# A decoder's sink attention: the biases of its projections as a third TensorE product, and half of the heads exponentiated by ScalarE straight from PSUM

## The chip, the cores and the metric

One Trainium2 chip; the program runs on all 8 cores, each with 2 of the 16 sequences, with no exchange between cores. The metric is the device time of the slowest core in microseconds, of one execution of the whole program. A change is told from no change when it moves this time by more than about 1%.

## The reference

The program is a decoder of four layers with three sublayers each (attention, cross-attention or memory attention, feed-forward), each added to `x` after a layer norm. The change touches one of the twelve, the self-attention of the third layer (128 tokens a sequence, 32 query heads, 8 key heads, head size 64, float32):

```python
q = einsum('bqm,muh->bquh', x, Wq) + bq            # 256 -> 32 heads x 64
k = einsum('bkm,mvh->bkvh', x, Wk) + bk            # 256 -> 8 heads x 64
v = einsum('bkm,mvh->bkvh', x, Wv) + bv
q = interleaved_rope(q, cos, sin) * 64 ** -0.25
k = interleaved_rope(k, cos, sin) * 64 ** -0.25
scores = einsum('bquh,bkuh->buqk', q, repeat(k, 4))
combined = concatenate([scores, sinks per head], -1)      # one more logit a row, no value
probs = softmax(combined)[..., :-1]
out = einsum('buqk,bkuh->bquh', probs, repeat(v, 4))
y = einsum('bquh,uhm->bqm', out, Wo) + bo
```

The window mask of the reference (128) hides nothing at 128 tokens. The scale of the scores is 1/8 in all, and the kernel applies it in the exponential.

## The kernel before

Every sublayer writes one program for each engine, and the engines meet only at semaphores, with one barrier of all engines after every third sublayer (`PARTS`). Sink attention is the seventh sublayer, so it begins right behind such a barrier. Its weights were loaded during the sublayer before; those of the next ones are loaded while it runs (SyncE issues them at its start). An instruction waits in its engine's order: what stands behind it on the same engine waits too.

The work of `sink_attention` is laid out in 20 steps, and each engine goes through the same steps:

- **Pieces** (steps 0 to 11, number n). For each of the 2 sequences: k, v, q0, q1, q2, q3, each 128 tokens x 512 columns. TensorE makes a piece in one PSUM bank, with two contraction blocks in float32 (L2123; 4 matmul records a piece). Pieces alternate between two banks up to step 8 and use one bank from step 9 on. VectorE adds the bias (L2241 for v; L2245 for q and k, into the tile `raw`). For q and k it then makes three products for the rotation out of `raw` (L2252 with the cosines; L2255 and L2257 with the sines), GpSimd adds them (L2100), three steps later TensorE transposes the sum (L2132), and ScalarE copies the transpose out of PSUM (L2198).
- **Units** (u = 0 to 7, begun at steps 6, 7, 9, 10, 12, 13, 14, 15). A unit is 8 heads: 128 query tokens x 2 x 512 scores in two PSUM banks. TensorE makes the scores (L2143) once VectorE has moved those of the unit before out of the banks. VectorE takes the largest score of each head (L2266), the larger of that and the sink (L2270), the sink's difference (L2274), and the scores' difference into SBUF (L2276, two instructions of 512 columns; semaphore `moved`). ScalarE exponentiates the sinks (L2202) and all 1024 columns in SBUF (L2203). VectorE adds up the rows of 8 heads (L2228), adds the sink (L2231) and inverts (L2234); this `invert_total` of unit u stands on VectorE ahead of the largest scores of unit u+1. GpSimd multiplies by the inverse (L2106).
- **Two, three and four slots later** TensorE transposes the unit's probabilities (L2154), ScalarE copies them (L2191), TensorE multiplies with v (L2165) and ScalarE copies that (L2207), TensorE multiplies with the output weights (L2175). On ScalarE the copy of the probabilities of unit u-2 stands ahead of the exponentials of unit u; before it writes, it waits until TensorE has multiplied unit u-3 with v, because the buffer `pT` is single. On TensorE a step's order is: piece, transposes of the rotation, scores(u), transposes(u-2), product with v(u-3), output product(u-4).

The layer norm at the sublayer's start: VectorE (L267), TensorE transposes (L285), ScalarE copies to `xn_features` (L294, in `normalise`). At the end ScalarE and VectorE split the first expert weights of a later sublayer (L383, L390), and VectorE adds the result to `x` (L2223).

## Time and profile before

| | |
|---|---|
| time, median of 3 runs | 630.85 us (628.35 to 632.83) |
| profiled execution's own time | 629.97 us |
| its span on the slowest core (core 0) | 628.2 us |
| spans of the eight cores | 621.7 to 628.2 us |
| sink attention on core 0 | from 416.7 us to 512.4 us |
| busy, share of the span | TensorE 86%, VectorE 63%, ScalarE 52%, GpSimd 41% |
| granted TensorE clock, shares of full speed | core 0 0.935, core 4 (the fastest, 621.7 us) 0.947 |

The time is a little longer than the span because it includes what lies around the first and the last instruction. Shares of busy time are averages over twelve sublayers with different limits; those of one sublayer are in the rows below.

### The profile page before, as it was taken

What the parts mean: (1) busy time and instruction counts of PE and PEld (TensorE: products, weight loads), DVE (VectorE), ACT (ScalarE), POOL (GpSimd) and SP (SyncE); (2) the same over time, 40 slices, a digit from 0 to 9 for tenths busy, and PEclk for the clock granted to TensorE, in tenths of its full rate; (3) what the DMA queues carried; (4) which work ended last, traced back from release to release, by engine and by line L of the source; (5) the groups of instructions that cost most, each with busy time, mean ns of one, the idle gap of its engine ahead of it and who ended that gap; (6) DMA issues with size and microseconds to landing.
All of it is one profiled execution on the core that took longest, in us unless ns stands there. A gap on an engine that the chain in (4) does not pass through costs nothing. (4 is left out here: it accounts for less than half of the span.)

```text
span 628.2 us, 10514 instructions; the slowest of 8 cores (621.7 to 628.2 us)
## 1 busy us (share of the span) xinstructions
PE 541.4 (86%) x3680; PEld 447.6 (71%) x3680; DVE 395.5 (63%) x1043; ACT 326.5 (52%) x729; POOL 259.8 (41%) x233
## 2 busy tenths in 40 slices
PE   3999977898799789988969999869778888689997
PEld 2999974554699689984447888855445567469997
DVE  2578766899355356676876544237898845465554
ACT  4877733997664465533456664311233433336663
POOL 2556534011556254404695754203243311015884
PEclk9999997799899699999999998888779998579999
DMA  8970009200380660006000006605000039300000
GB/s 259 323 262 2 2 1 316 104 1 2 104 308 2 204 207 2 2 1 235 1 2 1 2 0 220 226 1 216 1 1 0 1 128 333 159 0 2 1 3 18
DMA packets 4084, 57.33 MB, mean 91 GB/s; under 512 B 576, under 2 KB 832, under 8 KB 1856
## 3 DMA queue, kind: packets, MB, share of 16 engines
q1 hardware_dynamic: 4032, 56.66, 26.5%
q8 instruction: 30, 0.49, 0.3%
q14 instruction: 22, 0.18, 0.1%
HBM read 56.40 MB, written 0.26 MB: 90 GB/s over the span
## 5 line engine op out<-in xcount | busy, mean ns | idle before, releaser
L390 POOL TENSOR_TENSOR exact_parts<-arena,exact_parts 128x768 fp32r<-128x768 f32 x36 | 66.5, 1849 | 31.0 <-PE bank L1205 23.7
L251 POOL TENSOR_TENSOR norm_sb<-norm_sb,half_sb 128x1 f32<-128x1 f32 x24 | 13.7, 580 | 92.5 <-DVE norm_sb L216 50.9
L383 ACT ACTIVATE exact_parts<-arena 128x768 fp32r<-128x768 f32 (+1 forms) x43 | 34.5, 823 | 30.3 <-PE bank L1205 24.9
L1170 PE MATMUL bank<-exact_parts 128*128 128x256 f32 x156 | 41.1, 285 | 0.0
L1171 PE MATMUL bank<-exact_parts 128*128 128x256 f32 x156 | 40.8, 283 | 0.0
L192 PE MATMUL bank<-const_sb 128*128 128x128 f32 x148 | 23.3, 320 | 15.5 <-PEq L2961 11.1
L1271 DVE TENSOR_TENSOR exact_parts<-bank,exact_parts 128x256 fp32r<-128x256 f32 x39 | 16.5, 424 | 30.9 <-ACT exact_parts L1231 30.8
L192 PEld LDWEIGHTS bank<-const_sb 128*128 128x128 f32 x148 | 22.9, 236 | 17.0 <-issue 11.8
L490 PE MATMUL bank<-exact_parts 128*128 128x256 f32 x96 | 26.6, 297 | 6.0 <-ACT exact_parts L589 6.0
L917 ACT ACTIVATE arena<-arena 128x256 f32<-128x256 f32 x64 | 29.0, 504 | 5.1 <-DVE arena L984 5.1
L1176 PE MATMUL bank<-exact_parts 128*128 128x256 f32 x156 | 31.4, 283 | 0.0
L2106 POOL TENSOR_TENSOR arena<-arena 128x1024 f32<-128x1024 f32 x8 | 15.2, 1900 | 36.1 <-DVE arena L2234 36.1
L1171 PEld LDWEIGHTS bank<-exact_parts 128*128 128x128 f32 x156 | 29.9, 192 | 0.0
L1170 PEld LDWEIGHTS bank<-exact_parts 128*128 128x128 f32 x156 | 29.9, 192 | 0.0
L456 POOL TENSOR_TENSOR exact_parts<-arena,exact_parts 128x512 fp32r<-128x512 f32 x16 | 23.4, 1466 | 11.2 <-ACT exact_parts L589 11.2
L1472 POOL TENSOR_TENSOR exact_parts<-arena,exact_parts 128x768 fp32r<-128x768 f32 x8 | 16.2, 2029 | 28.2 <-ACT exact_parts L1603 28.2
L2123 PE MATMUL bank<-arena,xn_features 128*128 128x512 f32 x48 | 27.1, 709 | 0.9 <-ACT xn_features L294 0.5
L849 PE MATMUL bank<-const_sb,arena 128*128 128x128 f32 x128 | 21.2, 296 | 6.6 <-ACT arena L910 5.5
L984 DVE CUSTOM_DVE_ANT_0 arena<-arena 128x256 f32<-128x256 f32 x64 | 26.7, 453 | 0.0
L491 PE MATMUL bank<-exact_parts 128*128 128x256 f32 x96 | 25.7, 288 | 0.0
L642 DVE TENSOR_TENSOR exact_parts<-arena,exact_parts 128x768 fp32r<-128x768 f32 x16 | 21.9, 1367 | 4.8 <-ACT exact_parts L589 4.8
L978 DVE TENSOR_TENSOR arena<-bank,arena 128x512 f32<-128x512 f32 x32 | 21.6, 678 | 4.7 <-PE bank L833 4.7
(404 smaller groups left out, 1845.1 us busy)
## 6 DMA issues: line engine op xcount, KB each, us to landing
arena<-in_w_L0a SPq DMA_DIRECT2D x7, 1280.0 KB, 22.5
arena<-in_w_L3late SPq DMA_DIRECT2D x1, 8064.0 KB, 27.7
arena<-in_w_L2a SPq DMA_DIRECT2D x1, 6800.0 KB, 24.8
arena<-in_w_L1a SPq DMA_DIRECT2D x1, 6280.0 KB, 23.0
arena<-in_w_L1x SPq DMA_DIRECT2D x1, 6272.0 KB, 22.6
arena<-in_w_L0f SPq DMA_DIRECT2D x1, 6088.0 KB, 23.4
arena<-in_w_L1f SPq DMA_DIRECT2D x1, 3608.0 KB, 13.8
arena<-in_w_L3f SPq DMA_DIRECT2D x1, 1552.0 KB, 14.1
```

The source lines that it names most:

```text
L192: core.nc.tensor.matmul(core.bank[1][:, D:D + P], core.ident, core.ident, start=True, stop=True)
L383: self.nc.scalar.activation(exact(self.high[:, i % self.slots, :]), self.chunk(i), ACT.Copy).then_inc(self.high_done, 1)
L390: on.tensor_tensor(exact(self.low[:, i % self.low_slots, :]), self.chunk(i), self.high[:, i % self.slots, :], ALU.subtract).then_inc(self. ...
L456: nc.gpsimd.tensor_tensor(low(r, part), pairs[:, r, lo:hi], wh[:, r % SLOTS, lo:hi], ALU.subtract).then_inc(wl_vo_done, 1)
L490: nc.tensor.matmul(bank, wide(high(h // 2, part))[:, i, k, :], xh[:, k, :], start=(k == 0), stop=False)
L491: nc.tensor.matmul(bank, wide(high(h // 2, part))[:, i, k, :], xl[:, k, :], start=False, stop=False)
L917: last = nc.scalar.activation(probs[:, u % SM, half * D:(half + 1) * D], sm[:, u % SM, half * D:(half + 1) * D], ACT.Exp, bias=peak_neg[:, ...
L984: last = nc.vector.tensor_tensor_reduce(out=part, in0=part, in1=fill[:, half * D:(half + 1) * D], scale=1.0, scalar=3e38, op0=ALU.add, op1 ...
L1170: nc.tensor.matmul(banks[n], high[:, n * KD + k, :], xh[:, k, :], start=(k == 0), stop=False)
L1171: nc.tensor.matmul(banks[n], high[:, n * KD + k, :], xl[:, k, :], start=False, stop=False)
L1176: last = nc.tensor.matmul(banks[n], low[:, n * KD + k, :], xh[:, k, :], start=False, stop=(k == KD - 1))
L2123: last = nc.tensor.matmul(piece_bank(n)[:, :], xcur[:, k, i * P:(i + 1) * P], rhs[:, k, :], start=(k == 0), stop=(k == KD - 1))
```

## The change

Three things change in `sink_attention`.

First, the biases. ScalarE writes the rounded bias rows of k, v and q (512, 512 and 2048 columns, 64 partitions) into `exact_parts` ahead of everything else that it does in the sublayer, the copies of the layer norm too; VectorE fills `all_rows` with 1/32 and, behind the layer norm, replaces 32 of the 64 partitions by what the rounding lost. TensorE adds a third product to each piece, 64 rows deep and 512 columns wide, in the rounded format. VectorE's two bias additions go, the rotation's products read the piece in PSUM, and its bank is free only when the last of the three has read it. ScalarE copies v out of PSUM.

Second, the softmax. VectorE makes the negated, scaled maximum `peak_neg` in one instruction. ScalarE exponentiates the first four heads of a unit straight from PSUM, one instruction a head, with that as bias and with the row sum as a second output. VectorE moves and sums only the other four; ScalarE exponentiates these when they are moved. The scores of the next unit wait for both.

Third, ScalarE's `round_select` moves from the sublayer's start to step 6, and ScalarE exponentiates the sinks last in a unit.

```diff
     def _(pe):
         n_tensor(pe)
+        pe.wait_ge(rows_set, 1)
...
                 for k in range(KD):
-                    last = nc.tensor.matmul(piece_bank(n)[:, :], xcur[:, k, i * P:(i + 1) * P], rhs[:, k, :],
-                                            start=(k == 0), stop=(k == KD - 1))
-                last.then_inc(piece_made, 1)
+                    nc.tensor.matmul(piece_bank(n)[:, :], xcur[:, k, i * P:(i + 1) * P], rhs[:, k, :], start=(k == 0), stop=False)
+                pe.wait_ge(bias_done, BIASES.index(kind[0]) + 1)
+                nc.tensor.matmul(piece_bank(n)[:, :], exact(all_rows[0:2 * ROWS, :]), exact(piece_bias(kind)),
+                                 start=False, stop=True).then_inc(piece_made, 1)
...
                 if u:
+                    pe.wait_ge(heads_done, u)
                     pe.wait_ge(moved, u)
...
     def _(act):
+        act.wait_ge(core.weights_loaded["L2a"], 16)
+        act.wait_ge(core.sublayer_done, s["n"])
+        for kind in BIASES:
+            lo, hi = bias_at[kind]
+            nc.scalar.activation(exact(bias_rows[0:2 * ROWS, lo:hi]), w["b" + kind][0:2 * ROWS, :], ACT.Copy).then_inc(bias_high_done, 1)
         n_scalar(act)
-        expert.round_select(act)
         for step in range(STEPS):
+            if step < NP and KINDS[step % NK] == "v":
+                i = step // NK
+                act.wait_ge(piece_made, step + 1)
+                nc.scalar.copy(v[:, i, :], piece_bank(step)[:, :]).then_inc(v_done, 1)
+            if step == SLOT[0]:
+                expert.round_select(act)
...
+                act.wait_ge(peak_done, u + 1)
+                if u >= SM:
+                    act.wait_ge(p_turned, u - SM + 1)
+                if u >= 2:
+                    act.wait_ge(p_done, u - 1)
+                for m in range(4):
+                    last = nc.scalar.activation(sm[:, u % SM, 0, m * P:(m + 1) * P], s_bank[0][:, m * P:(m + 1) * P], ACT.Exp,
+                                                bias=peak_neg[:, u % 2, m:m + 1], scale=0.125,
+                                                accum_out=total[:, u % 2, m:m + 1])
+                last.then_inc(heads_done, 1)
                 act.wait_ge(moved, u + 1)
-                nc.scalar.activation(sink_part[:, u % 2, :], sink_part[:, u % 2, :], ACT.Exp, scale=0.125)
-                nc.scalar.activation(sm[:, u % SM, :, :], sm[:, u % SM, :, :], ACT.Exp, scale=0.125).then_inc(exp_done, 1)
+                nc.scalar.activation(sm[:, u % SM, 1, :], sm[:, u % SM, 1, :], ACT.Exp).then_inc(exp_done, 1)
+                nc.scalar.activation(sink_part[:, u % 2, :], sink_part[:, u % 2, :], ACT.Exp).then_inc(sink_done, 1)
...
     def _(dve):
+        nc.vector.memset(all_rows[0:2 * ROWS, :], 1.0 / ROWS).then_inc(rows_set, 1)
         n_vector(dve)
...
+            nc.vector.tensor_tensor(exact(bias_rows[low_rows, lo:hi]), w["b" + kind][low_rows, :], bias_rows[low_rows, lo:hi],
+                                    ALU.subtract).then_inc(bias_done, 1)
...
-            nc.vector.tensor_reduce(total[:, u % 2, :], sm[:, u % SM, :, :].rearrange("p e (m d) -> p (e m) d", m=4),
-                                    AX, ALU.add).then_inc(summed, 1)
+            nc.vector.tensor_reduce(total[:, u % 2, 4:8], fours(sm[:, u % SM, 1, :]), AX, ALU.add).then_inc(summed, 1)
             dve.wait_ge(summed, u + 1)
+            dve.wait_ge(heads_done, u + 1)
+            dve.wait_ge(sink_done, u + 1)
...
-                    nc.vector.tensor_tensor(raw[:, r % 2, :], piece_bank(n)[:, :], bias, ALU.add).then_inc(piece_done, 1)
...
-                nc.vector.tensor_tensor(peak[:, u % 2, :], peak[:, u % 2, :], sink, ALU.max).then_inc(peak_done, 1)
+                nc.vector.scalar_tensor_tensor(out=peak_neg[:, u % 2, :], in0=peak[:, u % 2, :], scalar=-0.125,
+                                               in1=sinks_neg[:, eight], op0=ALU.mult, op1=ALU.min).then_inc(peak_done, 1)
...
-                nc.vector.tensor_tensor(sink_part[:, u % 2, :], sink, peak[:, u % 2, :], ALU.subtract)
-                for e in range(2):
-                    last = nc.vector.tensor_tensor(fours(sm[:, u % SM, e, :]), fours(s_bank[e][:, :]),
-                                                   peak[:, u % 2, 4 * e:4 * e + 4].unsqueeze(2).to_broadcast([P, 4, P]),
-                                                   ALU.subtract)
-                last.then_inc(moved, 1)
+                nc.vector.tensor_tensor(sink_part[:, u % 2, :], peak_neg[:, u % 2, :], w["sinks"][:, eight], ALU.add)
+                nc.vector.scalar_tensor_tensor(out=fours(sm[:, u % SM, 1, :]), in0=fours(s_bank[1][:, :]), scalar=0.125,
+                                               in1=peak_neg[:, u % 2, 4:8].unsqueeze(2).to_broadcast([P, 4, P]),
+                                               op0=ALU.mult, op1=ALU.add).then_inc(moved, 1)
```

## Rows read from the trace of the kernel before

**Rows 1.** Busy time by stretch, core 0: us from:to, length, each engine's busy time, granted clock, DMA share
```profile
418.00:442.00 24.00, 21.39 (x72) 10.76 (x72) 15.30 (x29) 4.44 (x7) 7.38 (x7) 0.86 0.37 143
442.00:470.00 28.00, 20.10 (x92) 12.05 (x93) 26.06 (x49) 7.43 (x15) 9.38 (x6) 0.76 0.00 1
470.00:512.00 42.00, 35.53 (x224) 24.18 (x223) 28.99 (x53) 19.70 (x37) 12.52 (x8) 1.00 0.00 1
```

**Rows 2.** Timeline, start of the sublayer and pieces: start us, us, engine, line [idle before <-releaser]
```profile
419.97 0.68 PE L192 MATMUL bank<-const_sb 128*128 128x128 f32 x4 [3.68 <-PEq L2961]
421.06 0.89 ACT L294 ACTIVATE xn_features<-bank 128x256 f32<-128x256 f32 x2 [8.05 <-PE bank L285]
422.00 9.92 PE L2123 MATMUL bank<-arena,xn_features 128*128 128x512 f32 x16 [0.47 <-ACT xn_features L294]
...
432.96 1.26 DVE L2252 TENSOR_TENSOR arena<-arena,const_sb 128x512 f32<-128x512 f32 x1
...
438.32 1.16 PE L2143 MATMUL bank<-arena 64*128 64x128 f32 x16
...
442.51 1.27 DVE L2266 TENSOR_REDUCE arena<-bank 128x4 f32<-128x512 f32 x2
```

**Rows 3.** Prices elsewhere: groups by form (busy, mean ns), all of core 0
```profile
L373 ACT ACTIVATE exact_parts<-arena 128x2816 fp32r<-128x2816 f32 x1 | 2.5, 2550 | 2.9 <-DVE x_tokens L2617 2.9
L383 ACT ACTIVATE exact_parts<-arena 128x512 fp32r<-128x512 f32 x4 | 2.2, 624 | 0.0
L1950 ACT ACTIVATE arena<-arena 128x256 f32<-128x256 f32 x32 | 18.9, 593 | 8.4 <-DVE arena L2006 8.1
```

**Rows 4.** Timeline, TensorE at full clock: products of the rounded format, 512 columns
```profile
108.43 0.63 PE L778 MATMUL bank<-exact_parts 128*128 128x512 f32 x1
108.85 0.63 PE L777 MATMUL bank<-exact_parts 128*128 128x512 f32 x1
```

**Rows 5.** Timeline, units 4 to 6 on VectorE, TensorE, ScalarE
```profile
475.01 1.24 DVE L2266 TENSOR_REDUCE arena<-bank 128x4 f32<-128x512 f32 x2
...
482.31 1.24 DVE L2266 TENSOR_REDUCE arena<-bank 128x4 f32<-128x512 f32 x2
...
484.42 0.17 DVE L2274 TENSOR_TENSOR arena<-arena 128x8 f32<-128x8 f32 x1
...
487.01 1.22 DVE L2228 TENSOR_REDUCE arena<-arena 128x8 f32<-128x1024 f32 x1 [1.22 <-ACT arena L2203]
488.58 1.24 DVE L2266 TENSOR_REDUCE arena<-bank 128x4 f32<-128x512 f32 x2
489.85 0.81 DVE L2270 TENSOR_TENSOR arena<-arena 128x8 f32<-128x8 f32 x1
...
485.94 1.16 PE L2143 MATMUL bank<-arena 64*128 64x128 f32 x16 [0.64 <-DVE arena L2276]
...
489.23 1.07 ACT L2191 COPY arena<-bank 128x512 f32<-128x512 f32 x2 [1.78 <-PE bank L2165]
490.19 0.60 ACT L2198 COPY arena<-bank 128x512 f32<-128x512 f32 x1
```

**Rows 6.** Timeline, exponentials of 256 columns from PSUM with bias and row sum
```profile
558.17 0.47 ACT L2675 ACTIVATE arena<-bank,arena 128x256 f32<-128x256 f32 x1
...
558.62 0.47 ACT L2675 ACTIVATE arena<-bank,arena 128x256 f32<-128x256 f32 x1
```

**Rows 7.** Timeline, GpSimd beside a small VectorE instruction with two inputs in SBUF
```profile
329.06 1.04 POOL L1843 TENSOR_TENSOR arena<-arena 128x512 f32<-128x512 f32 x1
...
329.82 0.30 DVE L2006 SCALAR_TENSOR_TENSOR arena<-arena 128x2 f32<-128x2 f32 x1
```

**Rows 8.** Timeline, scores behind pauses of TensorE, and the last multiplication
```profile
462.55 2.08 PE L2143 MATMUL bank<-arena 64*128 64x128 f32 x16 [3.98 <-DVE arena L2276]
...
500.14 1.08 PE L2165 MATMUL bank<-arena 128*64 128x512 f32 x4 [1.94 <-ACT arena L2207]
...
501.30 1.93 POOL L2106 TENSOR_TENSOR arena<-arena 128x1024 f32<-128x1024 f32 x1 [4.38 <-DVE arena L2234]
```

More of the change, by code:

```diff
@@ L2062, in sink_attention @@
     xcur = core.xnT.rearrange("p k b t -> p k (b t)")
-    raw, cos_part, sin_part, turned_in = (carve(2, 512) for _ in range(4))
+    cos_part, sin_part, turned_in = (carve(2, 512) for _ in range(3))
     qT, kT, v = carve(2, 16, P), carve(2, 4, P), carve(2, 512)
     sm, pT, oT = carve(SM, 2, 512), carve(2, 512), carve(2, 512)
-    peak, sinks, sink_part, total = carve(2, 8), carve(32), carve(2, 8), carve(2, 8)
+    peak, peak_neg, sinks_neg, sink_part, total = carve(2, 8), carve(2, 8), carve(32), carve(2, 8), carve(2, 8)
     p_bank, x_bank, s_bank, t_bank, o_bank, y_bank = (
@@ L2110, in _, with bank_read @@
     def _(pe):
+        def bank_read(n):
+            if KINDS[n % NK] == "v":
+                pe.wait_ge(v_done, n // NK + 1)
+            else:
+                pe.wait_ge(parts_done, ROPES.index(n) + 1)
         n_tensor(pe)
+        pe.wait_ge(rows_set, 1)
         pe.wait_ge(s["features_done"], B)
@@ L2151, in _ @@
                     pe.wait_ge(pT_done, u)
+                else:
+                    bank_read(SLOT[LAG_T] - 2)
                 for e in range(2):
@@ L2212, in _ @@
     def _(dve):
+        nc.vector.memset(all_rows[0:2 * ROWS, :], 1.0 / ROWS).then_inc(rows_set, 1)
         n_vector(dve)
         dve.wait_ge(core.weights_loaded["L2a"], 16)
-        nc.vector.tensor_scalar(sinks, w["sinks"], 8.0, None, ALU.mult).then_inc(sinks_done, 1)
+        for j, kind in enumerate(BIASES):
+            lo, hi = bias_at[kind]
+            low_rows = slice(ROWS, 2 * ROWS)
+            dve.wait_ge(bias_high_done, j + 1)
+            nc.vector.tensor_tensor(exact(bias_rows[low_rows, lo:hi]), w["b" + kind][low_rows, :], bias_rows[low_rows, lo:hi],
+                                    ALU.subtract).then_inc(bias_done, 1)
+        nc.vector.tensor_scalar(sinks_neg, w["sinks"], -1.0, None, ALU.mult).then_inc(sinks_done, 1)
         dve.wait_ge(sinks_done, 1)
@@ L2238, in _ @@
                 n, i, kind = step, step // NK, KINDS[step % NK]
-                dve.wait_ge(piece_made, n + 1)
-                if kind == "v":
-                    nc.vector.tensor_tensor(v[:, i, :], piece_bank(n)[:, :], w["bv"], ALU.add).then_inc(piece_done, 1)
-                else:
+                if kind != "v":
                     r = ROPES.index(n)
-                    bias = w["bk"] if kind == "k" else w["bq"][:, 512 * int(kind[1]):512 * int(kind[1]) + 512]
-                    nc.vector.tensor_tensor(raw[:, r % 2, :], piece_bank(n)[:, :], bias, ALU.add).then_inc(piece_done, 1)
-                    dve.wait_ge(piece_done, n + 1)
+                    dve.wait_ge(piece_made, n + 1)
                     if r >= 2:
@@ L2250, in _ @@
                     sin = core.constant("sin2").unsqueeze(1)
[L2251 to L2252 removed]
+                    nc.vector.tensor_tensor(cos_part[:, r % 2, :].rearrange("p (a d) -> p a d", a=16),
+                                            piece_bank(n)[:, :].rearrange("p (a d) -> p a d", a=16),
                                             cos.to_broadcast([P, 16, 32]), ALU.mult)
[L2254 removed]
+                    out, src = eights(sin_part[:, r % 2, :]), eights(piece_bank(n)[:, :])
                     nc.vector.scalar_tensor_tensor(out=out[:, :, 0:32], in0=src[:, :, 32:64], scalar=-1.0,
@@ L2268, in _ @@
                 dve.wait_ge(peaks, u + 1)
-                sink = sinks[:, 8 * a:8 * a + 8]
-                nc.vector.tensor_tensor(peak[:, u % 2, :], peak[:, u % 2, :], sink, ALU.max).then_inc(peak_done, 1)
+                eight = slice(8 * a, 8 * a + 8)
+                nc.vector.scalar_tensor_tensor(out=peak_neg[:, u % 2, :], in0=peak[:, u % 2, :], scalar=-0.125,
+                                               in1=sinks_neg[:, eight], op0=ALU.mult, op1=ALU.min).then_inc(peak_done, 1)
                 dve.wait_ge(peak_done, u + 1)
```

22 lines of the change are left out of this document (13 added, 9 removed).

## The prediction

> **What bounds the kernel now.** I read the spans of the cores first: all eight run the same chain, and the slowest differs from the fastest by 6.5 us, with a lower clock (both in the table above). Then the busy time by stretch inside the sublayer, and the timeline of each stretch. Three stretches have three limits.
>
> (a) 418 to 442: TensorE. It is busy for 21.4 of 24 us and starts at half clock (1.2 GHz) behind the barrier's pause; granted 0.86 on the mean [rows 1, 2]. From 422.00, when the normalised features are there, seven pieces and three sets of transposes follow without a pause up to the scores of unit 0 at 438.32. VectorE, 3 us behind with its rotations, comes to their maxima at 442.51 [rows 2].
> (b) 442 to 470: a round trip. VectorE is busy 26 of 28 us, but TensorE also waits for `moved` twice, for 3.7 and 4.0 us, and both times works on at half clock: scores that take 1.16 us at full clock take 2.08 [rows 1, 2, 8] (the second time's row stands there; the first is like it).
> (c) 470 to 512: full clock. A unit costs 488.58 - 482.31 = 6.27 us, and this is a loop of VectorE and ScalarE alone: maxima, L2270, L2274, two moves, then 1.22 us of waiting while ScalarE exponentiates all eight heads, then sum and inverse [rows 5]. L2270 takes 0.81 us where such an instruction takes 0.17 alone, because GpSimd multiplies meanwhile.
>
> **The start: +1.95 us.** ScalarE must round the bias rows before it copies the features. L294 idled 8.05 us before 421.06, but that cover is mostly the barrier's: nothing runs before about 419.95 [rows 2]. A rounding of 512 columns costs 0.62 us, 0.54 when the next starts behind it; 2816 columns cost 2.55, so 2048 about 0.2 + 2048 x 0.83 ns = 1.9 [rows 3]. From 419.95: 0.54 + 0.54 + 1.9 = 423.0 instead of 421.06. Everything behind shifts by 1.95. Bounds: 0 if ScalarE leaves the barrier early, 2.3 at the unpipelined prices. VectorE's three subtractions (some 0.7, 0.7 and 2.3 us at L2276's pace) end near 425.4; the first piece needs only k's, long before its bias product, so they lie beside TensorE's work. `round_select` at step 6 runs while ScalarE waits for maxima: 0.
>
> **Seven bias products on (a): +3.0 us.** Neighbouring 512-column products of the rounded format start 0.42 to 0.43 us apart at full clock [rows 4]; no row has 64 rows, but 32 to 128 rows stream the same columns, so I take 0.43. 7 x 0.43 = 3.0 before the scores of unit 0, all on the path since TensorE has no gap there. At half clock one costs 0.85, and the later start may save 1 us if the clock rises at the same moment as before: bounds +2.0 to +3.9. So scores(0) start S = 438.3 + 1.95 + 3.0 = 443.3. VectorE's rotation drops from about 2.6 us (0.68 bias, 1.26 for L2252 behind GpSimd [rows 2]) to 1.4, so it now stands waiting: maxima(0) start at S + 1.15 = 444.5, 2.0 later than 442.51. The 3 us by which VectorE was behind pay for part of the addition.
>
> **The price of a head on ScalarE.** From PSUM with bias and sum, 256 columns repeat every 0.45 us, accumulator read included; 128 fewer columns at 0.83 ns are 0.1 less: 0.35 and for four heads, to the end of the last read, 1.5 us [rows 6]. Such instructions with 256 columns from SBUF take 0.59 each [rows 3]: taken whole, that is the upper bound, 2.4 for four. PSUM is the operand here, so 1.5.
>
> **Stretch (b), from maxima(0) to maxima(4): 32.5 us before (442.51 to 475.01 [rows 2, 5]), 27.4 after.** Counted from S. Unit 0: maxima to 2.4, heads 2.75 to 4.25, scores(1) 4.4 to 5.55 (a pause of 0.7 us, not 3.7). The other four heads 0.57 (ScalarE's copies of 512 columns take 0.60 [rows 5]), sum 0.7 (half of 1.22, and a start), add and inverse 0.3: maxima(1) at 5.9. GpSimd multiplies from 6.05 to 7.95, and `peak_neg`, with two inputs in SBUF, ends with it: L2006 is the same kind of instruction and ended at 330.12, with GpSimd's at 330.10 [rows 7]. Heads(1) 8.0 to 9.5; moved 8.85; rotation of piece 8 to 10.25; only then is its bank read, so piece 9, which before waited for one VectorE instruction and now for three, is done at 12.5; rotation 9 and inverse(1) to 14.95. Maxima(2) there; GpSimd holds `peak_neg` until 17.0, then the sink's sum through its next addition (1.25 us, the sum of a rotation that has been waiting) until 18.25; moved 19.0. Scores(3) 19.15, no earlier than before (462.5 against 462.55), but behind a pause of about 2 us, not 4.0. Pauses up to 1.94 us left the clock at full speed [rows 1, 8], so I take full clock here: scores, transposes, product with v and the next piece save some 2.8 us (0.92 for the scores, as much each for the transposes and the product, which are as long). Then maxima(3) at 21.4, ScalarE's copy to 23.45, heads(3) to 25.0, two more copies to 26.9, transposes, scores(4) 27.4 to 28.55. Maxima(4) at S + 28.6 = 471.9 against 475.01: 3.1 us earlier.
>
> **Stretch (c): little.** VectorE loses 0.6 of moving and 0.5 of summing a unit. But a new loop of ScalarE and TensorE is late next: heads(u-1), 0.15, scores(u), transposes(u-2), product with v(u-3), up to ScalarE's copy 3.29 us after the scores' start, copy 0.96, heads(u). The single `pT` and the order on both engines close it. 0.15 + 3.29 + 0.96 + 1.5 = 5.9, and 0.6 more where a rotated piece is copied between, as at 490.19: 6.5 [rows 5]. VectorE's own loop is 1.24 + 0.84 + 1.5 + 0.57 + 1.05 = 5.2 plus gaps, so covered. From maxima(4): heads(4) end at 33.8, (5) 40.35, (6) 46.9, (7) 52.85, the last multiplication of GpSimd 54.5 to 56.4. That is 27.8 us where 475.01 to 503.23 was 28.2 [rows 5, 8]. Behind it nothing changes: transposes, v, output, the split of expert weights end with TensorE.
>
> **Sum.** +2.0 at maxima(0), -5.1 in (b), -0.4 in (c): -3.5 us; with the clock rising early in (a), -4.5. I take -3.9: the profiled 629.97 becomes 626.1, and the median 630.85, 0.88 above it, 627.0.
>
> The Trainium skill (SBUF — State Buffer, section "SBUF: two separate sides") has GpSimd and a VectorE instruction with two SBUF inputs exclude each other for a whole instruction, whoever is first. By that rule this edit puts ScalarE's heads behind GpSimd too, through `peak_neg`, and the sum stays as it is worked out from L2006; if `peak_neg` is too small to be held, it is rival 3's.
>
> **Rivals.**
> 1. The clock still falls once in (b), because a pause is half a us longer than I work out. For: both old pauses ended at half clock. Against: 2 us is half of them. Price 2.8 us: -1.1, so 629.7.
> 2. Slower: a head costs 0.60, the price of the row from SBUF. Six groups of heads lie on the chain (u = 0 and 3 to 7), 0.9 us each, +5.4: 632.4. It decides from 0.51 us a head on (3.9 / 6 = 0.65 us a group). Against it: L2675 reads PSUM at 0.45 for twice the columns.
> 3. Faster than I say: GpSimd does not hold `peak_neg` (maxima(2) and moved(2) 1.9 us earlier), and ScalarE's roundings fit into the barrier (1.95 us): -7.8, so 623. Against it: L2006's row, and no engine shows work before 419.9.
> 4. Nothing arrives: the slowest core is set elsewhere. Core 0 is 6.5 us behind core 4 with the lower clock, mostly in other sublayers; shifting these by 4 us may change who is lucky. 631.
>
> **How the numbers follow.** Forecast 0.50; rival 1 0.14, rival 2 0.10, rival 3 0.16, rival 4 0.10. The forecast's own bounds are -2 to -6.2. The range leaves out the tails of rivals 2 and 3: 622.5 to 632.5. Less than 1% (6.3 us) is what a measurement can't tell from no change. Faster by more: most of rival 3 and the forecast's edge, 0.2; slower by more needs rival 2 with a lost clock, 0.06; within, 0.74.
>
> **What would show it.** In the profile after: L294's successor near 423; scores(0) near 443; granted clock 1.00 from 430 to 508; ScalarE's heads 0.35 us apart; ScalarE's copy of probabilities directly ahead of the heads in units 4 to 7, 5.9 to 6.5 us a unit; `peak_neg` 0.8 us long. Wrong is the forecast if the clock falls to 0.50 in (b), if four heads take over 2 us, or if VectorE waits for ScalarE less than 1 us a unit.

## The result, and the profile after

| | before | after |
|---|---|---|
| time, median of 20 runs | 631.22 us | 627.99 us |
| ratio, 95% interval | | 0.9933 (0.9910 to 0.9955) |
| profiled execution, its slowest core | 629.97 us, 628.2 us | 630.00 us, 628.2 us |
| sink attention on core 1 | 91.4 us | 87.6 us |

The ratio is -4.2 us; the forecast, 627.0 against 630.85, was a ratio of 0.9939, -3.9 us. The ratio leaves out the executions in which the cores of a die ran longer at a lower granted clock; the medians of all twenty, in the first line, differ by 3.2 us. The interval does not hold 1, but the change is smaller than the 1% named ahead of the prediction. "Sink attention" in this table and below runs from the first DMA that SyncE issues in the sublayer (`memory_mask`) to the start of the last addition to `x`. In the kernel before it takes 91.4 to 92.1 us on seven cores, after 87.4 to 88.2 on all eight. Core 2 of the kernel before, with 89.8, is taken up below: its clock fell later than that of the others.

The two profiled executions don't show the gain in their spans. Core 0 enters the sublayer 1.48 us later in the second (421.40 against 419.92), leaves it 2.4 us earlier (509.59 against 512.0), and ends both at 628.2: what other sublayers gain and lose from one execution to the next is as large as the change. That is why everything below is read from the sublayer and not from the span.

Line numbers have moved: pieces are L2138, bias products L2140, scores L2160, transposes L2173, the product with v L2184; VectorE's maxima L2308, `peak_neg` L2312, the sink's sum L2317, the move L2318; ScalarE's rounding L2205, copy of the probabilities L2220, rotation copy L2227, heads L2236, the other four L2241; GpSimd's multiplication L2113.

The page of the kernel after, part 1:

```profile
PE 543.4 (87%) x3692; PEld 447.5 (71%) x3692; DVE 378.2 (60%) x1027; ACT 337.9 (54%) x798; POOL 259.3 (41%) x233
```

Over the whole span VectorE has 17 us less to do than before, ScalarE 11 more. Busy time by stretch, core 0, cut at maxima(0) and maxima(4) (columns as in [rows 1]):

```profile
419.50:446.30 26.80, 23.26 (x72) 10.76 (x73) 12.71 (x26) 6.85 (x11) 7.10 (x7) 0.81 0.36 127
446.30:473.19 26.89, 22.12 (x130) 12.22 (x131) 21.20 (x45) 14.32 (x51) 12.19 (x9) 1.00 0.00 1
473.19:509.59 36.40, 32.68 (x198) 22.41 (x199) 18.88 (x43) 21.54 (x66) 10.02 (x7) 1.00 0.00 1
```

The second row is the one to read. Between the same two instants, cut at 442.51 and 475.01 in the trace of before, VectorE was busy for 29.97 of 32.50 us before and for 21.20 of 26.89 after: 8.8 us of its work are gone and the stretch is 5.6 us shorter, so its waits have grown from 2.5 to 5.7 us. And the granted clock is 1.00 where the same cut of before has 0.79 ([rows 1], cut a little differently: 0.76).

The start, the pieces and the bias products, the answer to [rows 2] and [rows 4]:

```profile
421.45 1.20 PE L192 MATMUL bank<-const_sb 128*128 128x128 f32 x4 [3.69 <-PEq L3002]
421.50 2.95 ACT L2205 ACTIVATE exact_parts<-arena 64x512 fp32r<-64x512 f32 x3 [7.03 <-PEq L3002]
424.36 0.63 ACT L294 ACTIVATE xn_features<-bank 128x256 f32<-128x256 f32 x2
425.09 3.75 PE L2138 MATMUL bank<-arena,xn_features 128*128 128x512 f32 x4 [1.59 <-issue]
...
433.92 0.50 PE L2140 MATMUL bank<-exact_parts 64*128 64x512 f32 x1
434.36 1.98 PE L2138 MATMUL bank<-arena,xn_features 128*128 128x512 f32 x4
...
445.10 1.16 PE L2160 MATMUL bank<-arena 64*128 64x128 f32 x16
446.31 1.29 DVE L2308 TENSOR_REDUCE arena<-bank 128x4 f32<-128x512 f32 x2 [0.34 <-PE bank L2160]
```

The barrier is left at 421.45, 1.48 us later than before. The three roundings run from 421.50 for 2.95 us, and the pieces begin 3.64 us behind the barrier instead of 2.03. A bias product holds TensorE for 0.44 us until the next piece starts.

Heads on ScalarE, and a small VectorE instruction beside GpSimd (the answer to [rows 6] and [rows 7]):

```profile
447.83 0.37 ACT L2236 ACTIVATE arena<-bank,arena 128x128 f32<-128x128 f32 x1 [0.74 <-DVE arena L2312]
...
448.19 0.36 ACT L2236 ACTIVATE arena<-bank,arena 128x128 f32<-128x128 f32 x1
...
449.12 0.21 ACT L2236 ACTIVATION_READ_ACCUMULATOR arena<-bank,arena 128x1 f32 x1
...
451.09 1.90 POOL L2113 TENSOR_TENSOR arena<-arena 128x1024 f32<-128x1024 f32 x1 [0.48 <-DVE arena L2281]
...
452.20 0.81 DVE L2312 SCALAR_TENSOR_TENSOR arena<-arena 128x8 f32<-128x8 f32 x1
```

One head every 0.35 us, four with the last read in 1.50. `peak_neg` takes 0.17 us in unit 0 and 0.81 here, and ends with GpSimd's multiplication, at 453.01 against 452.99.

Units 4 to 6, the answer to [rows 5]:

```profile
473.19 1.29 DVE L2308 TENSOR_REDUCE arena<-bank 128x4 f32<-128x512 f32 x2 [1.31 <-PE bank L2160]
...
478.35 1.16 PE L2160 MATMUL bank<-arena 64*128 64x128 f32 x16 [0.73 <-issue]
...
479.84 1.24 DVE L2308 TENSOR_REDUCE arena<-bank 128x4 f32<-128x512 f32 x2
...
481.64 1.07 ACT L2220 COPY arena<-bank 128x512 f32<-128x512 f32 x2 [2.31 <-PE bank L2184]
482.60 0.60 ACT L2227 COPY arena<-bank 128x512 f32<-128x512 f32 x1
483.08 0.39 ACT L2236 ACTIVATE arena<-bank,arena 128x128 f32<-128x128 f32 x1
...
484.71 1.16 PE L2160 MATMUL bank<-arena 64*128 64x128 f32 x16 [0.73 <-issue]
...
486.20 1.24 DVE L2308 TENSOR_REDUCE arena<-bank 128x4 f32<-128x512 f32 x2
```

This is the loop of the prediction. From scores(5) at 478.35 it goes to ScalarE's copy 3.29 us later, which had waited 2.31 us for the product with v; the copies take 1.44 us to the first head, the heads and the wait 1.63 us to the scores of unit 6 at 484.71. That is 6.36 us a unit.

TensorE's pauses and the end, the answer to [rows 8]:

```profile
455.13 1.98 PE L2138 MATMUL bank<-arena,xn_features 128*128 128x512 f32 x4 [1.60 <-DVE arena L2299]
463.93 1.16 PE L2160 MATMUL bank<-arena 64*128 64x128 f32 x16 [1.54 <-DVE arena L2318]
498.63 1.93 POOL L2113 TENSOR_TENSOR arena<-arena 128x1024 f32<-128x1024 f32 x1 [4.01 <-DVE arena L2281]
...
509.59 0.42 DVE L2269 TENSOR_TENSOR x_tokens<-bank,x_tokens 128x256 f32<-128x256 f32 x1
```

The longest pause between maxima(0) and maxima(4) is 1.60 us, and the scores behind the pause take 1.16 us, their price at full clock (2.4 GHz).

### The profile page after: what moved, and what is told of

It is laid out like the page before. It is cut to its first block and busy times, and to the rows that moved or that the text cites. A ratio compares the mean times of both kernels' runs of the same rounds, so it can differ in the third digit from the quotient of the medians.

```text
span 628.2 us, 10606 instructions; the slowest of 8 cores (616.8 to 628.2 us)
## 1 busy us (share of the span) xinstructions
PE 543.4 (87%) x3692; PEld 447.5 (71%) x3692; DVE 378.2 (60%) x1027; ACT 337.9 (54%) x798; POOL 259.3 (41%) x233
## 5 line engine op out<-in xcount | busy, mean ns | idle before, releaser
L390 POOL TENSOR_TENSOR exact_parts<-arena,exact_parts 128x768 fp32r<-128x768 f32 x36 | 66.5, 1848 | 34.1 <-PE bank L1205 26.8
L251 POOL TENSOR_TENSOR norm_sb<-norm_sb,half_sb 128x1 f32<-128x1 f32 x24 | 13.7, 580 | 89.7 <-DVE norm_sb L216 47.8
L1170 PE MATMUL bank<-exact_parts 128*128 128x256 f32 x156 | 42.4, 292 | 0.0
L1171 PE MATMUL bank<-exact_parts 128*128 128x256 f32 x156 | 42.0, 290 | 0.0
L192 PE MATMUL bank<-const_sb 128*128 128x128 f32 x148 | 21.6, 305 | 15.8 <-PEq L3002 11.1
L192 PEld LDWEIGHTS bank<-const_sb 128*128 128x128 f32 x148 | 20.9, 219 | 17.0 <-issue 11.8
L1176 PE MATMUL bank<-exact_parts 128*128 128x256 f32 x156 | 32.2, 289 | 0.0
L490 PE MATMUL bank<-exact_parts 128*128 128x256 f32 x96 | 26.6, 298 | 5.9 <-ACT exact_parts L589 5.9
L1170 PEld LDWEIGHTS bank<-exact_parts 128*128 128x128 f32 x156 | 31.1, 199 | 0.0
L1171 PEld LDWEIGHTS bank<-exact_parts 128*128 128x128 f32 x156 | 31.0, 199 | 0.0
L2138 PE MATMUL bank<-arena,xn_features 128*128 128x512 f32 x48 | 25.4, 655 | 3.2 <-DVE arena L2299 1.6
L2113 POOL TENSOR_TENSOR arena<-arena 128x1024 f32<-128x1024 f32 x8 | 15.2, 1900 | 27.7 <-DVE arena L2281 27.7
L491 PE MATMUL bank<-exact_parts 128*128 128x256 f32 x96 | 25.7, 288 | 0.0
L1176 PEld LDWEIGHTS bank<-exact_parts 128*128 128x128 f32 x156 | 25.2, 199 | 0.0
## 6 DMA issues: line engine op xcount, KB each, us to landing
arena<-in_w_L3late SPq DMA_DIRECT2D x1, 8064.0 KB, 29.7
arena<-in_w_L1a SPq DMA_DIRECT2D x1, 6280.0 KB, 21.4
arena<-in_w_L0f SPq DMA_DIRECT2D x1, 6088.0 KB, 23.4
```

What stands on the lines that cost most here:

```text
L192: core.nc.tensor.matmul(core.bank[1][:, D:D + P], core.ident, core.ident, start=True, stop=True)
L390: on.tensor_tensor(exact(self.low[:, i % self.low_slots, :]), self.chunk(i), self.high[:, i % self.slots, :], ALU.subtract).then_inc(self. ...
L490: nc.tensor.matmul(bank, wide(high(h // 2, part))[:, i, k, :], xh[:, k, :], start=(k == 0), stop=False)
L491: nc.tensor.matmul(bank, wide(high(h // 2, part))[:, i, k, :], xl[:, k, :], start=False, stop=False)
L1170: nc.tensor.matmul(banks[n], high[:, n * KD + k, :], xh[:, k, :], start=(k == 0), stop=False)
L1171: nc.tensor.matmul(banks[n], high[:, n * KD + k, :], xl[:, k, :], start=False, stop=False)
```

## The experiments

They ran where the kernel before took 648 to 649.5 us, with a granted clock near 0.90 on some cores for the whole program. Ratios of whole executions are therefore wide, and I compare the sublayer, on cores of the profiled execution that had the same clock in it; cores that differ are named. The table has, from the sublayer's first DMA issue, the start of VectorE's maxima of units 0 and 4, the distance, the start of the last addition to `x`, and the granted clock from 25 to 50 us. Maxima(4) come a little behind these 50 us: in "before, clock held" the clock fell once more just ahead of them, which the column does not show.

| kernel | cores read | maxima(0) | maxima(4) | distance | end | clock |
|---|---|---|---|---|---|---|
| before | 1 | 22.3 | 54.4 | 32.1 | 91.4 | 0.75 |
| before, the core whose clock fell later | 2 | 21.5 | 52.8 | 31.3 | 89.8 | 0.86 |
| after | 1 | 24.3 | 51.2 | 26.9 | 87.6 | 1.00 |
| softmax part alone | 2, 3, 6, 7 | 22.3-22.5 | 52.1-52.4 | 29.8-29.9 | 89.7-90.2 | 0.80-0.82 |
| softmax part alone, clock kept | 1 | 22.0 | 49.7 | 27.7 | 87.2 | 0.97 |
| bias part alone | 1, 2, 3 | 24.1 | 58.2 | 34.1 | 97.0 | 0.80 |
| late rounding | 2, 3 | 23.6 | 50.5 | 26.9 | 86.9 | 1.00 |
| two `pT` | 0 to 5 | 24.1-24.6 | 50.9-51.4 | 26.8 | 84.2-84.8 | 1.00 |
| softmax part, clock held | 0 | 23.3 | 51.2 | 27.9 | 87.6 | 1.00 |
| bias part, clock held | 0, 1, 4, 6, 7 | 24.3-24.9 | 54.9-55.5 | 30.6 | 91.4-92.0 | 1.00 |
| before, clock held | 2, 3, 7 | 22.3-22.4 | 54.6 | 32.3 | 90.7 | 1.00 |
| late rounding, two `pT` | 0, 3, 4, 7 | 23.4-23.6 | 50.2-50.4 | 26.8 | 83.5-83.7 | 1.00 |
| late rounding, two `pT`, other cores | 1, 2, 5, 6 | 23.0-23.7 | 50.8-51.6 | 27.8 | 84.2-84.9 | 0.93 |
| softmax part, two `pT`, clock held | 0, 6 | 23.0 | 51.4-51.5 | 28.4-28.5 | 84.5-84.6 | 0.93 |
| longer pause | 0, 1, 2, 6 | 24.5-24.7 | 52.6-52.8 | 28.1 | 89.0-89.2 | 1.00 |
| longer pause, other cores | 3, 4, 5, 7 | 24.1-24.4 | 53.9 | 29.5-29.7 | 90.3 | 0.93 |

**1. The softmax part alone.** The biases go back to VectorE, with `raw`; heads, `peak_neg` and the four-head move stay.

```diff
-                nc.tensor.matmul(piece_bank(n)[:, :], exact(all_rows[0:2 * ROWS, :]), exact(piece_bias(kind)),
-                                 start=False, stop=True).then_inc(piece_made, 1)
+                last.then_inc(piece_made, 1)
...
+                    nc.vector.tensor_tensor(raw[:, r % 2, :], piece_bank(n)[:, :], bias, ALU.add).then_inc(piece_done, 1)
```

> Only the softmax of the change; the biases are added by VectorE as before. Measure: length of the sublayer, from the last addition to x ahead of it to its own last one (94.7 us before, 91.0 after, means of the eight cores; 95.3 and 91.5 on core 0), and the time. My theory (the biases' product costs 2.3 us up to the maxima of unit 0 and returns about 2 us in the middle, where VectorE's rotations are shorter; the softmax brings the gain): 90.5 to 91.5 us, 3 to 4.5 us faster than before, the same as the whole change. Rival (the gain comes from the eight microseconds of bias additions taken off the busiest engine): 93 us or more, at most 1.5 us faster.

Measured: 646.96 against 648.04 us, with no interval; the sublayer 89.7 to 90.2 us, some half of the gain. From addition to addition, as the expectation counts, it is 92.6 us on the mean of the cores, between theory and rival. Core 3's timeline shows where the rest stays:

```profile
444.55 2.08 PE L2145 MATMUL bank<-arena 64*128 64x128 f32 x16 [3.81 <-ACT arena L2209]
```

TensorE pauses for 3.81 us before the scores of unit 1 (and 2.85 before those of unit 3), and the scores behind take 2.08 us, as in the kernel before. Without the bias products VectorE is behind TensorE at the start and ScalarE's heads come late. Core 1 of the same execution started at another clock, paused for 1.58 us there, and kept a clock of 0.97: its distance is 27.7 us and its end 87.2, that of the whole change, with no product added.

**2. The bias part alone.** The rows, the third product and the copy of v by ScalarE stay; VectorE moves and ScalarE exponentiates all eight heads, as before.

```diff
-                    pe.wait_ge(heads_done, u)
...
+                nc.vector.tensor_tensor(sink_part[:, u % 2, :], sink, peak[:, u % 2, :], ALU.subtract)
+                for e in range(2):
+                    last = nc.vector.tensor_tensor(fours(sm[:, u % SM, e, :]), fours(s_bank[e][:, :]),
```

> Only the biases' product on TensorE, with rounding rows, v copied by ScalarE and the late round_select; the softmax is that of before. My theory: +2.3 us up to the maxima of unit 0, some 2 us back in the middle, 6.27 us a unit at the end: 94.5 to 95.5 us, within 1 us of before. Rival (taking 12 instructions of 0.68 us off VectorE pays by itself): 92 us or less, 3 us faster or more.

Measured: ratio 0.9992 (0.9954 to 1.0029), which a neutral change would give too; but the sublayer is 97.0 us on three cores, 5.6 more than before (95.2 on core 0). Theory and rival both expected less: from addition to addition the mean of the cores is 99.6 us. Core 3:

```profile
453.58 3.78 PE L2138 MATMUL bank<-arena,xn_features 128*128 128x512 f32 x4 [3.36 <-DVE arena L2287]
457.29 0.79 PE L2140 MATMUL bank<-exact_parts 64*128 64x512 f32 x1
...
459.06 2.08 PE L2159 MATMUL bank<-arena 64*128 64x128 f32 x16
```

Piece 9 needs piece 8's bank, which is free only behind three rotation instructions, and these stand behind VectorE's moves. The pause is 3.36 us, and piece, product and scores behind it run at half clock (1.2 GHz): 3.78, 0.79 and 2.08 us where 1.98, 0.44 and 1.16 is their price. So neither part gives its share alone: -1.5 and +5.6 make +4, and together they are -3.8.

**3. The rounding behind the features.**

```diff
+        n_scalar(act)
         for kind in BIASES:
...
-        n_scalar(act)
```

> The whole change, with one move: ScalarE copies the normalised features first and rounds the bias rows behind them. My theory (the start costs 1.6 us, TensorE's first piece waits for nothing else): the first piece 1.6 us earlier after the barrier, the sublayer 89.4 us, 5 to 5.5 us faster than before. Rival (the first bias product now waits for VectorE's subtraction, or the time comes back at the next wait): 90.5 to 91 us, as after.

Measured: ratio 0.9825 (0.9713 to 0.9936); the first piece starts at 2.6 instead of 3.69 us (core 2, against core 1 of the change), maxima(0) 0.7 earlier, and so is the end, 86.9. That is less than half of the 1.6 us of the theory. So the rounding ahead of the features costs 0.7 us there. Of the 1.07 us at the first piece 0.83 are left at the second (the first bias product takes 0.58 us until then, at a clock that has not risen yet, in the change 0.43) and 0.73 at scores(0). On cores 0 and 1 of this execution the clock fell behind the pause of 1.59 us ahead of piece 9, and their distance is 28.5 us.

**4. A second buffer for `pT`.**

```diff
-                if u:
-                    act.wait_ge(o_made, u)
+                if u >= 2:
+                    act.wait_ge(o_made, u - 1)
```

> The whole change, with two buffers pT in place of one, so that ScalarE's copy of the probabilities of unit u-2 no longer waits for the product with v of unit u-3. My theory (the loop of ScalarE and TensorE through the single pT sets 6.36 us a unit in units 4 to 6): 5.3 to 5.6 us a unit there (then VectorE's loop of 5.4 or TensorE's own work of 5.5 is the bound), the sublayer 88 to 88.5 us, 6 to 7 us faster than before. Rival (VectorE's loop through ScalarE's exponentials sets the unit): 6.2 to 6.36 us a unit, 90.7 to 91 us.

Measured: ratio 0.9816 (0.9771 to 0.9861), the sublayer 84.2 to 84.8 us on six cores, 3.2 less than the change from maxima(0) on. On cores 6 and 7 the clock fell at piece 9, behind a pause of 1.60 us; their distance is 28.4 us and the end at 87.9 and 88.9. Core 0, unit 6:

```profile
473.83 1.07 ACT L2220 COPY arena<-bank 128x512 f32<-128x512 f32 x2 [1.42 <-PE bank L2173]
...
475.27 0.39 ACT L2236 ACTIVATE arena<-bank,arena 128x128 f32<-128x128 f32 x1
...
477.10 1.16 PE L2160 MATMUL bank<-arena 64*128 64x128 f32 x16
...
479.32 0.59 ACT L2220 COPY arena<-bank 128x512 f32<-128x512 f32 x1 [1.42 <-PE bank L2173]
```

The copy is released by the transposes, L2173, and no longer by the product with v, L2184; it comes every 479.32 - 473.83 = 5.49 us, as the theory had it. The single buffer was what closed the loop.

**5 to 7. The clock held by idle products.** Ten products of 128 columns (20 matmul records, 2.4 us) go ahead of the scores of units 1 and 3 in the softmax part alone and in the kernel before; in the bias part alone eight go ahead of piece 9 and six ahead of the scores of unit 3. They write PSUM bank 6 while nobody uses it, and nothing reads them. This is an extra, the rest is computed as before.

```diff
+                if u in (1, 3):
+                    for _ in range(10):
+                        nc.tensor.matmul(core.bank[6][:, 0:P], core.ident, core.ident, start=True, stop=True)
                 pe.wait_ge(rope_done, ROPES.index(NK * i + 2 + a) + 1)
```

> The softmax alone (biases on VectorE), and ten products of the identity with itself, into the bank of the product with v while it is free, ahead of TensorE's waits for scores(1) and scores(3). They only fill its pauses, which were 3.81 and 2.85 us and left it at half clock. End of the sublayer behind its first load was 89.6 to 90.1 us without them (cores 2, 3, 6, 7), 91.4 to 92.1 before, 87.4 to 88.2 after. Theory now (the two parts of the change help each other through the clock: the bias products fill TensorE so that no pause lets it fall): 87 to 88 us, as much as the whole change. Rival (the biases' product brings its share by relieving VectorE, the clock is a bystander): 89 us or more.

Measured: ratio 0.9932 (0.9878 to 0.9985). On core 0 the distance is 27.9 us and the end 87.6, what the theory expected, though its maxima(0) come at 23.3 and not at 22.3 to 22.5 as in experiment 1 (granted clock 0.87 from 9 to 25 us). On the other cores the clock still falls behind a third pause, of 2.60 us, before the last rotation transposes ahead of unit 4: core 4 ends at 88.0, cores 1, 5, 6 and 7 at 88.3 to 88.9. (Cores 2 and 3 had a clock of 0.81 in the whole sublayer and end at 92.5 and 92.7.)

> The biases' product alone, with eight filling products ahead of the wait for the bank of piece 9 (a pause of 3.35 us, then half clock) and six ahead of scores(3). Its sublayer ended at 95.2 to 97.0 us without them. Theory (most of what this part costs alone is the clock that falls in the new wait for three VectorE instructions instead of one): 92.3 to 93.7 us. Rival (the longer wait for the bank and the late start cost this by themselves): 95 us or more.

Measured: 645.71 against 649.45 us, with no interval; the sublayer 91.4 to 92.0 us on five cores, that of the kernel before, 3 to 5.6 us less than in experiment 2 and a little less than the theory's 92.3 to 93.7. Three cores lose the clock later (0.91 from 50 us on) and end at 93.6 to 93.7.

> The kernel before with ten filling products ahead of scores(1) and of scores(3), where TensorE paused 3.7 and 4.0 us and worked on at half clock. My forecast priced the second fall at 2.8 us of the path. By that: 88.5 to 89.3 us instead of 91.4 to 92.1. Rival (VectorE's own chain hides most of it, since it comes to the maxima of unit 3 later than the slow scores do): 90.3 to 91 us, 1 us.

Measured: 648.97 against 649.45 us, with no interval; the sublayer 90.7 us, 0.8 less than core 1 of the kernel before, the rival's 1 us. Core 3 around units 3 and 4:

```profile
460.06 1.28 DVE L2279 TENSOR_TENSOR arena<-bank,arena 128x512 f32<-128x512 f32 x2
...
461.49 1.16 PE L2146 MATMUL bank<-arena 64*128 64x128 f32 x16 [1.76 <-DVE arena L2279]
...
464.82 1.24 DVE L2269 TENSOR_REDUCE arena<-bank 128x4 f32<-128x512 f32 x2
...
470.60 1.09 PE L2132 MATMUL bank<-const_sb,arena 128*128 128x128 f32 x4 [3.56 <-ACT arena L2201]
471.61 2.08 PE L2146 MATMUL bank<-arena 64*128 64x128 f32 x16
...
472.35 0.20 DVE L2237 RECIPROCAL arena<-arena 128x8 f32<-128x8 f32 x1
473.74 1.29 DVE L2269 TENSOR_REDUCE arena<-bank 128x4 f32<-128x512 f32 x2 [1.18 <-PE bank L2146]
```

The scores of unit 3 take 1.16 us instead of 2.08, and VectorE does not start their maxima any earlier: it comes to them at 464.82 without having waited. TensorE is done earlier and waits longer, 3.56 us before unit 4. Behind that pause its clock falls after all: the transposes take 1.09 us and scores(4) 2.08. VectorE is ready for maxima(4) at 472.55 and waits 1.18 us for these scores, where it waits for nothing in the kernel before. So the distance of 32.3 us, before 32.1 to 32.4, is not that of a clock held to its end. At full clock scores(4) would start 0.56 us behind the transposes (as on core 0 of this execution, 484.35 and 484.91) and end near 472.3, so maxima(4) could start near 472.55 and the distance be some 31.1 us. That is an estimate. Core 2 of the kernel before points the same way without any idle product: there the clock fell only behind scores(1) and scores(3), which took 1.19 and 1.16 us, and the distance is 31.3. In the kernel before, the lost clock cost about 1 us in this stretch.

The 0.8 us at the end arise behind maxima(4). Maxima(5) follow them after 6.3 us and not 7.3, because the sink's difference, a small VectorE instruction, no longer falls beside GpSimd's addition: on core 3 it took 1.19 us before and takes 0.17 here. (Core 6 and the four cores whose clock fell in other places too end at 93.3 to 95.1.)

**8. The late rounding and two buffers together.**

> The whole change with both improvements, rounding behind the features (-0.7 us measured) and two buffers pT (-3.2 us measured). If they add: end of the sublayer at 83.6 to 84.0 us, ratio 0.987 to 0.990. If the earlier start runs into the same wait of unit 1 and 2: 84.4 us.

Measured: ratio 0.9705 (0.9625 to 0.9786) from two executions, better than the 0.987 to 0.990 expected; the sublayer, 83.5 to 83.7 us on four cores, accounts for some 8 of about 649 us, a ratio of 0.988. There the gains of 3 and 4 add up, and it is the shortest sublayer of those with both parts. On the other four cores the clock fell at scores(3). Core 0, where it stayed:

```profile
469.56 1.16 PE L2160 MATMUL bank<-arena 64*128 64x128 f32 x16 [1.55 <-DVE arena L2318]
470.65 1.09 PE L2173 MATMUL bank<-const_sb,arena 128*128 128x128 f32 x8
```

and core 1, where it fell:

```profile
470.30 1.65 PE L2160 MATMUL bank<-arena 64*128 64x128 f32 x16 [1.54 <-DVE arena L2318]
471.88 1.97 PE L2173 MATMUL bank<-const_sb,arena 128*128 128x128 f32 x8
```

The pause is the one that the changed kernel has there, 1.54 us, and it was followed by either clock. The fall costs 1.0 us of distance, 27.8 against 26.8.

**9. The softmax part alone with two buffers and the clock held.** As experiment 5, with eight more idle products (into bank 7) in the third pause. To make room, `raw` is the tile of the cosine products, multiplied in place:

```diff
+    raw = cos_part
...
+                    halves = cos_part[:, r % 2, :].rearrange("p (a d) -> p a d", a=16)
+                    nc.vector.tensor_tensor(halves, halves, cos.to_broadcast([P, 16, 32]), ALU.mult).then_inc(parts_done, 1)
```

> The softmax part without the bias part (VectorE adds the biases, as before the change), with the second buffer for pT and with idle products of TensorE in its three long pauses (before the scores of units 1 and 3 and before the last rotation transposes ahead of unit 4), which write a bank that nobody reads. The sum of the bias goes into the tile of the cosine products, which is multiplied in place, to make room. My theory: the bias product is worth only what it does to TensorE's clock; then the sublayer, counted from its first DMA issue to the addition to x, takes 84.4 to 85.2 us here, where both parts with two buffers took 84.4 and with the late rounding 83.7. Rival: taking the bias additions off VectorE is itself worth something on the path between maxima(0) and maxima(4); then this kernel takes 86 us or more.

Measured: 646.02 against 649.23 us, with no interval. The sublayer is 84.5 to 84.6 us on cores 0 and 6, within the 84.2 to 84.8 of experiment 4, without a single bias product. Two things weigh against this kernel: the multiplication in place makes maxima(0) some 0.7 us later than in the kernel before (23.0 against 22.3), and the clock was not quite held (0.93; it fell once, behind a pause of 2.20 us). (On cores 1 and 7, whose clock was 0.81 and not 0.62 in the first 9 us, maxima(0) came 1.6 us earlier and the end is 82.8 to 83.0; cores 2 to 5 had 0.81 in the middle and at the end, and take 89.8 to 91.1.)

**10 and 11. The changed kernel with a longer pause.** The scores of unit 3 also wait for the rotation products of piece 10; experiment 11 adds the ten idle products ahead of that wait.

```diff
+                if u == 3:
+                    pe.wait_ge(parts_done, ROPES.index(10) + 1)
```

> The changed kernel, in which the scores of unit 3 also wait until VectorE has made the rotation products of piece 10. That makes TensorE's pause there some 1.4 us longer, 2.9 instead of 1.5. My forecast put 2.8 us of gain on TensorE's clock staying at full speed behind exactly this pause. Theory: behind a pause of 2.9 us the granted clock falls to half, as it does in the kernel before behind 3.7 and 4.0 us, and maxima(4) comes 2.0 to 2.8 us later than in the next kernel, which has the same wait and no fall. Rival: VectorE has the time anyway, as in the kernel before with its clock held, and maxima(4) comes at most 0.5 us later than in the next kernel.

> The same longer wait, with ten idle products of TensorE (20 matmul records, 2.4 us, into a bank that nobody reads then) in the pause. Granted clock 1.00 all through units 0 to 4 by both theories; maxima(4) 1.0 to 1.4 us later than in the changed kernel (the delay of the scores of unit 3 alone), and 2.0 to 2.8 us earlier than in the kernel with the wait and no such products (theory) or within 0.5 us of it (rival).

Measured: one execution of experiment 10 has both cases in it. Core 0, where the clock stayed:

```profile
473.02 1.16 PE L2162 MATMUL bank<-arena 64*128 64x128 f32 x16 [2.77 <-DVE arena L2301]
474.12 1.09 PE L2175 MATMUL bank<-const_sb,arena 128*128 128x128 f32 x8
475.14 1.08 PE L2186 MATMUL bank<-arena 128*64 128x512 f32 x4
```

and core 4, where it fell:

```profile
458.51 1.16 PE L2162 MATMUL bank<-arena 64*128 64x128 f32 x16 [2.76 <-DVE arena L2301]
459.60 1.82 PE L2175 MATMUL bank<-const_sb,arena 128*128 128x128 f32 x8
...
461.35 1.12 PE L2186 MATMUL bank<-arena 128*64 128x512 f32 x2
```

The pause is the same 2.76 or 2.77 us. On four cores the granted clock stays at 1.00, on the other four it falls behind the scores. From the scores of unit 3 to those of unit 4 it is 8.06 us on core 0 (473.02 to 481.08) and 9.68 on core 4 (458.51 to 468.19): 1.6 us more, all of it on the path; on cores 3, 5 and 7 it is 1.4 more. In experiment 11 seven of eight cores have a clock of 1.00 from 25 to 50 us, and maxima(4) follow the scores of unit 3 by 9.25 us on core 5, in the changed kernel by 9.26. So the clock is worth 1.4 to 1.6 us here, between the 2.0 to 2.8 of my theory and the 0.5 of the rival. Whole executions, 639.36 (ratio 0.9837, 0.9797 to 0.9878) and 638.07 against 649.23 us, don't resolve it.

**12. The changed kernel again.**

> The changed kernel again, on the chip of these runs, to stand beside the others. Sublayer 87.4 to 88.2 us on undisturbed cores as in its first profile; time 0.991 to 0.996 of the kernel before.

Measured: ratio 0.9896 (0.9858 to 0.9934), just below the 0.991 expected; the sublayer 87.4 to 87.8 us on every core, with a clock of 1.00 from 25 to 50 us on all eight.

## Why the prediction was right, and where a step failed

The time and its course were right; one reason for the middle stretch was not. Numbers of core 0, or of core 1 where both kernels are compared over a long stretch.

**The start.** Forecast +1.95 us at the first piece, measured +1.61 (3.64 against 2.03 behind the barrier), and on five of the cores only +1.1, where the first piece came later before. The roundings took 2.95 us and ran from the barrier on, as worked out; the two copies of features follow each other more closely than before. Experiment 3 gives what is left of it at maxima(0): 0.7.

**The bias products.** Forecast 0.43 us each and scores(0) 4.95 us later; measured 0.44 and 5.3 (23.65 against 18.35 behind the barrier), on core 1 5.0. So this part cost 3.7 to 3.9 us where 3.0 were forecast, at the upper end of its bounds of 2.0 to 3.9, and that scores(0) came close to the forecast 4.95 is luck: the start was forecast 0.3 to 0.8 us too long, this part too short by about as much. VectorE waited for them, as forecast, and maxima(0) came 2.3 us later (2.0 on core 1; forecast 2.0).

**Heads and `peak_neg`.** 0.35 and 1.50 us, to the digit, so rival 2 is out; rival 3's condition failed as well, since `peak_neg` is held. The Trainium skill (SBUF — State Buffer, section "SBUF: two separate sides") has a GpSimd instruction and a VectorE instruction with two SBUF inputs exclude each other; by that rule eight columns wait until GpSimd's instruction ends, as 512 would, and the row at 452.20 agrees, 0.81 us with its end on GpSimd's.

**From maxima(0) to maxima(4).** The instants counted from scores(0), forecast and measured: scores(1) 4.4 and 4.34, maxima(1) 5.9 and 5.83, piece 9 done 12.5 and 12.44, maxima(2) 14.95 and 14.78, scores(3) 19.15 and 18.83, maxima(3) 21.4 and 20.89, maxima(4) 28.6 and 28.09. The distance fell by 5.2 us on core 1 (5.6 on core 0, forecast 5.1).

**The step that failed** is "I take full clock here: scores, transposes, product with v and the next piece save some 2.8 us". The clock did stay up, but it did not give 2.8 us. It is worth about 1 us in the kernel before (experiment 7's estimate, and core 2 of that kernel, 31.3 against 32.1 to 32.4 us), since most of TensorE's slow instructions lay beside VectorE, which was busy 29.97 of 32.50 us. In the changed kernel a fall at scores(3) costs 1.0 us (experiment 8), at piece 9 1.6 (experiments 3 and 4), and behind a pause of 2.76 us 1.4 to 1.6. The larger part of the 5.2 us, some 4.2, is there with the clock held in both kernels; it is what remains of the 8.8 us of work taken off VectorE. Rival 1 was priced at the same 2.8 us and would have cost 1.0 to 1.6. The instants above came out right because I had followed the new chain instruction by instruction; the words about where the 2.8 come from were a shortcut.

The reason given for the full clock does not hold either: "Pauses up to 1.94 us left the clock at full speed". In the two executions profiled of the changed kernel all sixteen cores kept it. But the same pauses, 1.54 us ahead of scores(3) and 1.60 ahead of piece 9, were followed by half clock on four cores of experiment 8 and two each of experiments 3 and 4. That rival 1 did not come true is in part luck.

**What each part does** follows from the distances. Clock lost: before 32.1, softmax part 29.8, bias part 34.1. Clock held: softmax part 27.9, bias part 30.6, 26.9 for both, and for the kernel before some 31.1 by the estimate. With the clock held the softmax part thus gives about 3.2 us of distance, the bias part 0.5 and both 4.2; the clock adds 1.0 in the kernel before, 1.9 in the softmax part and 3.5 in the bias part. The bias part pays 2.0 at maxima(0), and at the end I find it worth nothing: 84.5 against 84.2 to 84.8 in experiments 9 and 4, and 87.2 against 87.4 to 88.2 on the core of experiment 1 that kept its clock. What it does here is to shorten TensorE's pauses; idle products did the same.

**Behind maxima(4).** Forecast -0.4 us to the end of the last multiplication, measured -0.85 (28.22 to 27.37). The loop was forecast at 5.9 us a unit, 6.5 with a rotation copy in it, and runs at 6.36 with one, while VectorE waits 2.4 to 2.9 us a unit for ScalarE; experiment 4 shows that it is the single `pT` that closes it. Behind the last multiplication the sublayer takes 0.2 to 0.3 us longer, which no step had.

**The sum.** Core 1: +2.0 at maxima(0), -5.2, -0.9, +0.3: -3.8 us; forecast -3.9. Rival 4, that the slowest core is set elsewhere, holds for the pair of profiled executions and not for the medians.

## What to carry to other kernels

Work taken off a busy engine pays only up to the next chain: write down the instants of the new chain one after the other, and see which releaser comes last, before you sum terms. Slow instructions on an engine with slack cost less than their sum (about 1 us here where 2.8 were added up), so price a lost clock by following the chain in the kernel after. And a clock that stayed up in one version can fall in the next one behind the same pause, so look at it on every core. When a new loop appears as the next limit, look for a single buffer in it: the second `pT` was worth nearly as much as the whole change (3.2 us), and with the late rounding the sublayer takes 83.5 to 83.7 us where it took 91.4, on the cores that kept their clock.

## What the runs showed of the hardware

- The length of a pause of TensorE alone did not settle which clock followed. 2.76 to 2.77 us left it at full on four cores and was followed by half clock on four others, in one execution; so did 1.54 us in another (experiment 8). Pauses of 1.54 to 1.60 us kept full clock on all eight cores of the changed kernel, and on cores 0 and 1 of experiment 3 1.59 us was followed by half clock, with a piece of 3.4 us instead of 1.98 on core 1. 3.27 us kept it on core 3 of experiment 7; 3.36, 3.81 and 3.98 us were followed by half clock in the rows above.
- Idle products in a pause hold the clock behind it: with 20 records of 128 columns in pauses of 3.7 and 4.0 us, the scores there took 1.16 us instead of 2.08.
- Where the first 9 us ran at a granted clock of 0.81 and not 0.62, maxima(0) came 1.6 us earlier in experiment 9, but only 0.1 to 0.6 in experiments 3 and 8. Why these differ is open.
